# A graph-attention layer with layernorm: VectorE's order in the edge loop is changed, and both ends are rewritten

### What is the reference?

```python
q = (x[src] @ qW).reshape(e, 4, 24)
k = (x[dst] @ kW).reshape(e, 4, 24)
v = (x[dst] @ vW).reshape(e, 4, 24)
exp_s = jnp.exp(jnp.clip(jnp.einsum('ehd,ehd->eh', q, k), -10.0, 10.0))
norms = jax.ops.segment_sum(exp_s, src, num_segments=6250)[src]
w = exp_s / (norms + 1e-08)
res = jax.ops.segment_sum(w[:, :, None] * v, src, num_segments=6250).reshape(6250, 96)
y = x + (x + res)
out = (y - mean(y)) / sqrt(var(y) + 1e-5)        # over the 96 features
```

### Which lines change?

In every iteration m VectorE's order is now: build the one-hot tile of m+2; weight v of m-1; add up the five results of m-2; then multiply q by the landed k of m, reduce, clip; then the sort unit. Before, the product of m stood first, and the additions were spread between the others. (In the last iterations the weighting stands behind the additions, and the registers with the block numbers are loaded one iteration earlier.) At the start, `src` is loaded in two parts, x has four buffers in place of two, the first projection stands behind the counts on TensorE, and the constants are made in `count`. At the end GpSimd keeps the division alone; the mean and variance come from bn_stats on VectorE in place of GpSimd's subtraction, ScalarE's squares and two reductions; the root and the scales are taken for two chunks at a time; and VectorE writes the last three blocks.

```diff
-        project_after = {"mark0": (0,), "count": (1,), "base0": (2, 3), "sel0": (4,), "table": (5, 6)}
+        project_after = {f"tally{len(ROUNDS[0]) - 1}": (0,), "count": (1,), "base0": (2, 3), "sel0": (4,), "table": (5, 6)}
...
-            sp.dma_start(src_i[:, :], src.rearrange("(p c) -> p c", c=EC)).then_inc(s_src, 16)
+            src_rows = src.rearrange("(p c) -> p c", c=EC)
+            sp.dma_start(src_i[:, 0:GC[0]], src_rows[:, 0:GC[0]]).then_inc(s_src[0], 16)
...
-                if i + 2 < NPC:
+                if i + 4 < NPC:
                     sp.wait_ge(s_xt, 2 * i + 2)
-                    load_x(i + 2, xc[:, i % 2], s_x[i % 2])
+                    load_x(i + 4, xc[:, i % 4], s_x[i % 4])
...
@@ VectorE, tiles(m, mm, sorts); build, multiply, weigh, reduce and clip hold the instructions of before
+                build()
+                if not (isinstance(m, int) and m >= NBT):
+                    weigh()
                 if there(m - 2):
-                    blks = blocks_of(mybir.EngineType.DVE, m - 2)
                     dve.wait_ge(s_res, m - 2 + 1)
...
+                for u in range(U):
+                    add_up(u)
+                if isinstance(m, int) and m >= NBT:
+                    weigh()
+                multiply()
+                reduce()
+                clip()
                 if sorts:
-                    unit(*sorts, between=lambda i: add_up(3 + i))
-                else:
-                    add_up(3)
-                    add_up(4)
+                    unit(*sorts)
...
@@ GpSimd, the end
-            for i in range(NPC + 2):
-                if i < NPC:
...
-                if i >= 2:
-                    j = i - 2
-                    pool.wait_ge(s_mean, j + 1)
-                    nc.gpsimd.tensor_tensor(cent[j], acc[:, j * PC:(j + 1) * PC, 0:D],
-                                            mean[:, j, :].unsqueeze(2).to_broadcast([P, PC, D]),
-                                            ALU.subtract).then_inc(s_cent, 1)
+            for i in range(NPC):
+                pool.wait_ge(s_den, 1 if i == 0 else 2)
...
@@ ScalarE, the end
+            for j, (a, b) in enumerate(PAIRS):
+                act.wait_ge(s_var, j + 1)
+                nc.scalar.activation(std[:, a * PC:b * PC], var[:, a * PC:b * PC], ACT.Sqrt).then_inc(s_std, 1)
+                act.wait_ge(s_inv, j + 1)
+                for i in range(a, b):
+                    for k in range(PC if i < NPC - 1 else 4):
+                        n = i * PC + k
+                        last = nc.scalar.activation(yout[i][:, k, :], acc[:, n, 0:D], ACT.Identity,
+                                                    scale=inv[:, n:n + 1], bias=shift[:, n:n + 1])
...
@@ VectorE, the end: total(i) for each chunk, spread_of and scale_of for each of PAIRS = [(0, 2), (2, 4), (4, 6), (6, NPC)]
+            for a, b in ((0, PC), (PC, NB)):
+                link(nc.vector.tensor_scalar(den[:, a:b, :], acc[:, a:b, D:RW], 1e-8, None, ALU.add))
+                nc.vector.reciprocal(den[:, a:b, :], den[:, a:b, :]).then_inc(s_den, 1)
...
+                for n in range(i * PC, (i + 1) * PC):
+                    last = nc.vector.bn_stats(stats[:, n, :], acc[:, n, 0:D])
```

More of the change, by code:

```diff
@@ L242, in gnn @@
         den = sb("den", [P, NB, HEADS], f32)
[L243 to L246, removed]
+        stats = sb("stats", [P, NB, 6], f32)
+        both = sb("both", [P, NB], f32)
+        apart = sb("apart", [P, NB], f32)
+        var = sb("var", [P, NB], f32)
+        std = sb("std", [P, NB], f32)
+        inv = sb("inv", [P, NB], f32)
+        shift = sb("shift", [P, NB], f32)
         kv_m = kv[:, :, :, :].rearrange("p r u d -> p (r u d)")
@@ L252, in gnn @@
         stg = kv_m[:, 0:3 * 3 * CH].rearrange("p (i b d) -> p i b d", i=3, d=3 * D)
-        xc = acc_m[:, 0:2 * CH].rearrange("p (i b d) -> p i b d", i=2, d=D)
-        xT = [acc_m[0:D, 2 * CH + i * PC * P:2 * CH + (i + 1) * PC * P].rearrange("p (b n) -> p b n", n=P)
+        xc = acc_m[:, 0:4 * CH].rearrange("p (i b d) -> p i b d", i=4, d=D)
+        xT = [acc_m[0:D, 4 * CH + i * PC * P:4 * CH + (i + 1) * PC * P].rearrange("p (b n) -> p b n", n=P)
               for i in range(2)]
@@ L261, in gnn @@
         xe = end_bufs(steps_m[:, 0:2 * NPC * CH].bitcast(f32), 0)
-        cent = [acc[:, i * PC:(i + 1) * PC, 0:D] for i in range(NPC)]
         yout = end_bufs(kv_m, 0)
-        sq = [kv_m[:, i * CH:(i + 1) * CH].rearrange("p (b d) -> p b d", d=D) for i in (NPC, NPC + 1, NPC + 2)]
+        PAIRS = [(0, 2), (2, 4), (4, 6), (6, NPC)]
         ps_a = pb("ps_a", [P, 512], f32)
@@ L271, in gnn @@
         ps_p = ps_r + ps_t
-        s_x = [sem("s_x0"), sem("s_x1")]
+        s_x = [sem(f"s_x{i}") for i in range(4)]
         s_xe = [sem(f"s_xe{i}") for i in range(NPC)]
         s_two = sem("s_two")
-        s_sum = sem("s_sum")
-        s_mean = sem("s_mean")
-        s_vsum = sem("s_vsum")
         s_xl = sem("s_xl")
         s_w = sem("s_w")
-        s_src = sem("s_src")
+        s_src = [sem("s_src0"), sem("s_src1")]
         s_dst = sem("s_dst")
@@ L336, in gnn @@
         s_y = sem("s_y")
+        s_ylast = sem("s_ylast")
+        s_bn = sem("s_bn")
         s_out = sem("s_out")
@@ L410, in _ @@
             load_x(1, xc[:, 1], s_x[1])
+            sp.dma_start(src_i[:, GC[0]:EC], src_rows[:, GC[0]:EC]).then_inc(s_src[1], 16)
             sp.dma_start(dst_i[:, :], dst.rearrange("(p c) -> p c", c=EC)).then_inc(s_dst, 16)
+            for i in (2, 3):
+                load_x(i, xc[:, i], s_x[i])
             sp.wait_ge(s_xpad, 1)
@@ L433, in _ @@
                 else:
+                    sp.wait_ge(s_ylast, 1)
                     sp.dma_start(out[i * PC * P:(NB - 1) * P, :].rearrange("(b p) d -> p b d", p=P),
@@ L488, in transpose_x @@
             def transpose_x(i):
-                pe.wait_ge(s_x[i % 2], 16 * (i // 2 + 1))
+                pe.wait_ge(s_x[i % 4], 16 * (i // 4 + 1))
                 if i == 0:
@@ L496, in transpose_x @@
                     for j in range(a, b):
-                        xb = xlast[:, :] if i * PC + j == NB - 1 else xc[:, i % 2, j, :]
+                        xb = xlast[:, :] if i * PC + j == NB - 1 else xc[:, i % 4, j, :]
                         last = nc.tensor.transpose(ps_q[h][0:D, (j - a) * P:(j - a + 1) * P], xb, ident_f[:, :])
@@ L770, in _ @@
                                        iota_f[:, 0:P].unsqueeze(2).to_broadcast([P, P, SU])))
[L771 to L779, removed]
             dve.wait_ge(s_const, 1)
@@ L794, in mark @@
                 if i == 0:
-                    if g == 0:
-                        dve.wait_ge(s_src, 16)
+                    if g < 2:
+                        dve.wait_ge(s_src[g], 16)
                     link(nc.vector.tensor_scalar(t, s, 7, None, ALU.logical_shift_right))
@@ L831, in pair, with constants @@
                                                      ALU.add))
+            def constants():
+                link(nc.vector.tensor_scalar(last_p[:, :], part_f[:, :], float(NB - 1), float(-NB), ALU.is_equal, ALU.mult))
+                for k in range(NCH):
+                    nc.vector.tensor_scalar(rows_f[:, k:k + 1], part_f[:, :], float(k * P), None, ALU.add)
+                for k, (a, b) in enumerate(((P * 8 - 1, 0), (-P * 8, 1), (-P * 8, 0), (P * 8, 0))):
+                    nc.vector.tensor_scalar(times_f[:, k:k + 1], part_f[:, :], 0.0, float(a), ALU.mult, ALU.add)
+                    nc.vector.tensor_scalar(plus_f[:, k:k + 1], part_f[:, :], 0.0, float(b), ALU.mult, ALU.add)
+                link(nc.vector.tensor_scalar(last_p[:, :], last_p[:, :], 1.0, None, ALU.add))
+                nc.vector.tensor_scalar(weigh_h[:, :], ones_h[:, :], last_p[:, 0:1], None, ALU.mult)
+                link(nc.vector.tensor_copy(iota_d, iota_f[:, 0:T1].unsqueeze(2).to_broadcast([P, T1, KD])))
             def count(g):
@@ L835, in count @@
                 _, _, _, kst, _ = group_views(g)
+                if g == 0:
+                    constants()
                 dve.wait_ge(s_tev, TV0[g + 1])
@@ L1022, in pick @@
                     dve.wait_ge(s_acc0, 1)
+            coming = {}
             def tiles(m, mm, sorts):
@@ L1032, in add_up @@
                                                 ALU.add).then_inc(s_acc, 1)
[L1034 to L1050, removed]
+                def build():
+                    n, nm = m + 2, (mm + 2) % R
+                    if there(n):
+                        wait(dve, s_ot, n - 3)
+                        wait(dve, s_onf, n - 3)
+                        nc.vector.tensor_tensor(ohb[:, nm % 4, :, :], iota_t[:, :, :],
+                                                loc_s[:, bass.ds(n * U, U)].unsqueeze(1).to_broadcast([P, P, U]),
+                                                ALU.is_equal).then_inc(s_one, 1)
@@ new lines, in multiply @@
+                def multiply():
+                    n, nm = m, mm
+                    if there(n):
```

(124 more changed lines are left out.)

9 lines of the change are left out of this document (3 added, 6 removed).

### Where does the old version spend its time?

The page is one execution under the profiler, slowest core; times in us unless marked ns, Lnnn a source line. Parts: engine busy times, 40 slices in busy tenths (PEclk is TensorE's granted clock), DMA queues, the critical chain, the costliest instruction groups (busy, mean ns, idle before and its releaser), DMA issues.

```text
span 1586.5 us, 23400 instructions
## 1 busy us (share of the span) xinstructions
PE 1060.4 (67%) x6502; PEld 937.9 (59%) x6503; DVE 1023.3 (65%) x2846; ACT 670.7 (42%) x1464; POOL 946.8 (60%) x911
## 2 busy tenths in 40 slices
PE   7881577766778776778776566778765566565560
PEld 5661466655667655667676565666655566564550
DVE  8973975668867568967656676666443444454466
ACT  4750366622577522468642223676222222221225
POOL 1107276655676665766665676776666666666635
PEclk9995598856688866689776657888655666665675
DMA  4202022222222222222222222222422222222212
GB/s 130 78 0 75 21 65 66 63 55 57 58 67 61 64 62 58 63 63 63 61 66 58 65 69 58 66 66 63 122 63 67 62 67 62 67 62 64 62 38 61
DMA packets 68298, 100.62 MB, mean 63 GB/s; under 512 B 33522, under 2 KB 53874, under 8 KB 68204
## 3 DMA queue, kind: packets, MB, share of 16 engines
q0 software_dynamic: 42240, 86.56, 20.0%
q1 hardware_dynamic: 25964, 12.94, 2.8%
HBM read 92.23 MB, written 7.22 MB: 63 GB/s over the span
## 4 chain that ended last, share of the span: by engine, by line
PE 24%; another core or an unknown queue 24%; ACT 18%; DVE 16%; issue 13%; DVEq 2%; DMA 1%; ACTq 1%; POOL 0%; SPq 0%
ACT steps_m L672 11%; PE ps_r L620 7%; PE ps_q L608 7%; ACT oneh L723 3%; DVE acc L1031 3%; ACT onehT L717 2%; PE ps_a L594 2%; PE ps_b L594 2%; PE ps_t L629 2%; DVEq L392 2%; DVE prod L1039 1%; DVE place_m L940 1%; DMA acc<-in_x_dram 1%; DVE steps_m L800 1%
## 5 line engine op out<-in xcount | busy, mean ns | idle before, releaser
L466 POOL DMA_INDIRECT kv<-kv_table,dst_s x880 | 912.0, 1036 | 558.5 <-issue 508.1
L608 PE MATMUL ps_q<-qt,onehT 128*128 x1760 | 343.0, 364 | 291.5 <-ACT onehT L717 257.3
L608 PEld LDWEIGHTS ps_q<-qt,onehT 128*128 128x128 f32 x1760 | 312.4, 270 | 322.7 <-issue 321.0
L620 PE MATMUL ps_r<-wv,oneh 128*128 128x100 f32 x1760 | 335.3, 358 | 75.6 <-DVE wv L1046 57.6
L672 ACT ACTIVATE steps_m<-iota_f,pos_t 125x283 f16<-125x283 f32 (+4 forms) x778 | 323.4, 500 | 97.4 <-remote 73.0
L620 PEld LDWEIGHTS ps_r<-wv,oneh 128*128 128x128 f32 x1760 | 315.0, 271 | 81.8 <-DVE wv L1046 60.2
L717 ACT ACTIVATE onehT<-ps_t 128x640 f32<-128x640 bf16 x176 | 123.6, 703 | 549.2 <-remote 369.6
L1031 DVE TENSOR_TENSOR acc<-acc,ps_r 128x100 f32 x880 | 223.1, 254 | 123.0 <-remote 39.4
L1039 DVE TENSOR_TENSOR prod<-ps_q,kv 128x480 f32<-128x480 f32 x176 | 115.1, 654 | 192.0 <-remote 165.0
L594 PE MATMUL ps_a<-steps_m,place_m 125*128 125x283 f16 (+4 forms) x778 | 210.8, 305 | 31.2 <-issue 29.6
L594 PE MATMUL ps_b<-steps_m,place_m 125*128 125x283 f16 (+4 forms) x778 | 209.9, 303 | 22.5 <-issue 22.0
(11 more groups left out here) (185 smaller groups left out, 692.6 us busy)
## 6 DMA issues: line engine op xcount, KB each, us to landing
kv<-kv_table,dst_s POOLq DMA_INDIRECT x880
kv_table<-kv SPq DMA_DIRECT2D x7, 672.0 KB, 3.5
acc<-in_x_dram SPq DMA_DIRECT2D x6, 336.0 KB, 4.6
steps_m<-in_x_dram SPq DMA_DIRECT2D x6, 336.0 KB
out_dram<-kv SPq DMA_DIRECT2D x6, 336.0 KB
src_i<-in_src_dram SPq DMA_DIRECT2D x1, 415.0 KB
dst_i<-in_dst_dram SPq DMA_DIRECT2D x1, 415.0 KB
acc<-in_x_dram SPq DMA_DIRECT2D x1, 288.0 KB, 4.2
```

The lines of the kernel that those rows point to most:

```text
L466: nc.gpsimd.indirect_dma_start(kv[:, nm, u, :], None, kv_dram, bass.IndirectOffsetOnAxis(ap=dst_s[:, n * U + u:n * U + u + 1], axis=0)).th ...
L608: last = nc.tensor.matmul(ps_q[nm % 2][:, u * D:(u + 1) * D], onehT[:, nm % 2, u * P:(u + 1) * P], qt[:, bass.ds(blks[u], 1), :].rearrange ...
L620: last = nc.tensor.matmul(ps_r[nm % 2][:, u * RW:(u + 1) * RW], oneh[:, nm % 2, u, :], wv[:, nm % 2, u, :], start=True, stop=True)
```

### How long did it take before?

| | before |
|---|---|
| median of three runs | 1589.07 us |
| the profiled execution: its own time, its span | 1588.95 us, 1586.5 us |
| TensorE (matmul) busy, instructions | 1060.4 us (67%), 6502 |
| VectorE busy | 1023.3 us (65%), 2846 |
| ScalarE busy | 670.7 us (42%), 1464 |
| GpSimd busy | 946.8 us (60%), 911 |
| mean granted TensorE clock (share of full speed) | 0.711 |
| HBM read, written | 92.23 MB, 7.22 MB |

### Did it help?

Run time went up by 2.1%.

The changed kernel took 1622.57 us (median of nine, 1615.26 to 1624.54) beside 1588.55 us of the kernel before on the same chip (median of ten): 1.021 times, 95% interval 1.0189 to 1.0231. The profiled execution took 1622.01 us with a span of 1620.2 us.

What follows compares the result with a forecast made beforehand. The prediction took GpSimd's gathers to bound the edge loop and the end to be on the path; 6 us (loop) + 12 (end) + 1 (start) = 19 us won, giving 1570 us, 1546 to 1588 in 8 of 10 cases.

Steps and rivals of the forecast that it cites:

- 12 at the end: End of the kernel: 11 us given back from reciprocal to ScalarE's last output, plus perhaps 1 us in the last iterations.
- In the edge loop the gathers set the pace.: Edge loop: GpSimd's gathers bound it, ten per 15.26 us; VectorE's slack does not make a gather shorter.
- I count 6 us won in the loop.: Edge loop: 6 us won from some 84 us in which GpSimd waits for a group's sort or a buffer.
- Product, reduction and clip now follow each other directly, each waiting for the one before.: VectorE in the edge loop: a cost set against buffers freed earlier by the earlier weighting; no size of its own.
- The way to be slower that it named: Woven-in sort: later product delays clip, exponential, TensorE's q by 0.4 us in most of some 100 iterations; 40 us, 1610 us; slower: 0.12.
- That gives back 11 us, and the last iterations perhaps 1.: End: 36.3 us from reciprocal to ScalarE's last output become about 25, giving 11 us; last iterations perhaps 1 us more.
- the 12 assumed: End: GpSimd's seven divisions at about 1.5 us each, stretched by VectorE beside it to perhaps 12 us.
- where 19 was reckoned: End: VectorE's sum and statistics end some 19 us after the first division.
- The 2.4 us a chunk: End: VectorE's sum and statistics for one chunk, some 2.4 us by estimate.
- where 5 was reckoned: End, after the statistics: variance, root, scale and outputs still queued on ScalarE (0.27 us each) add 5 us.
- 1 us at the start.: Start: first part of `src` lands some 3 us before 7.78, but constants return later on the same engine; 1 us won.

### Why was the prediction wrong?

The forecast was 1570 us, 6 us won in the edge loop, 12 at the end and 1 at the start. Measured were 1622.57 us: 37.9 us lost in the loop, 4.2 us won at the end, nothing at the start.

**The main cause.** The change puts VectorE's instructions in an order in which VectorE itself takes longer for the same work, and in the first 121 iterations, where the sort of the next group runs on it too, VectorE sets much of the pace: 36.0 of the 37.9 us were lost there. With the old order put back alone, and the new ends kept, the kernel took 0.9949 times the kernel before, where the change took 1.021. Two things make the new order longer, each shown by a run that changed it alone. The five additions stand in a row, and each waits for the one before: 0.40 us apart, where the instruction behind an addition starts after 0.17 us if it doesn't wait for it. With the old order kept and only the additions put in a row, the kernel went from 0.9949 to 1.0029 times the kernel before. In the new order with the registers loaded behind the weighting, taking four additions out of the row gave more, 1.0127 to 1.0011; but that also parted product, reduction and clip and put the product ahead of these additions. And the five registers are loaded at the front of an iteration, where after a piece of the sort VectorE has nothing left to do: one instruction of 1.18 us, 1.34 us with nothing running. Moved behind the weighting, the load took the changed kernel from 1.021 to 1.0127; moved to the front in the old order, it took the old loop with the new ends from 0.9949 to 1.0085.

By these runs the 2.6% between the two orders are 0.8% for the registers and 1.8% for the rest: 0.8 to 1.2% for the row, 0.6 to 1.0% for what goes with the product's move. Most of these steps compare ratios from different sessions, so they are good to some 0.3% each, and to some 0.6% for the old order with the load at the front. TensorE's clock is no rival for the whole: its mean granted clock in the first 121 iterations was 0.72 of full speed where it had been 0.73, and its matmuls were busy for 713.1 us there beside 706.7, 6 us of the 36.

**"In the edge loop the gathers set the pace."** This holds in the last 54 iterations alone: 397.3 us before, 399.2 after, ten gathers in 15.2 us in both. The forecast read its rhythm of ten gathers there, at 1344 to 1360 us, and took it for the whole loop. There even the idle time that the change made costs nothing: ahead of the one-hot tile VectorE was idle for 64 us in these iterations, and the pace stayed.

**"I count 6 us won in the loop."** This is the step that failed: 37.9 us were lost. It asked what VectorE's earlier weighting could give to GpSimd, and not what the new order costs VectorE. The wait before the product did go, from 192.0 us to 0.2; but 115.2 us came up before the one-hot tile, and the idle time before the additions rose from 123.0 to 208.0 us, most of it inside the row. VectorE's busy time rose as well, from 1018.3 us with the new ends and the old loop to 1094.7, with the same instructions in the loop. GpSimd's idle time, of which the forecast wanted to win a part, rose by 52 us.

**"Product, reduction and clip now follow each other directly, each waiting for the one before."** The forecast named this as a cost against its gain. It is the right kind of cost, not priced, and seen at the wrong place. For product and reduction it is 0.11 to 0.12 us each (0.68 to 0.69 us from start to start, 0.56 to 0.57 before). For the five additions, which the forecast didn't look at, it is 0.23 us each. The Trainium skill, page "VectorE: DVE Perf Modes", section "The DRAIN you can't avoid", states that eight copies with a semaphore after each take no longer than with one after the last. In this trace, where an addition waits for the semaphore of the addition just before it, the wait is not free: 0.40 us against 0.17 us from start to start, and here the measurement decides.

**The way to be slower that it named**, a later product that holds up the clip, the exponential and TensorE's next q, came close in size (40 us, beside 37.9 lost in the loop), but by luck for the most part: other mechanisms made more than half of it. With one-hot tile, weighting and first addition left in front of the product, and neither row nor early registers, 0.6% was lost against the new ends alone; with all five additions in a row, the product behind them took 1.0% more than the product first. So 0.6 to 1.0%, 10 to 16 us, goes with the product's move. In the first of these two, additions part product, reduction and clip; in the second they follow each other directly. Whether the loss is the late product itself, this direct sequence or, in part, the spread between sessions, no run told apart.

**In the woven iterations** the longer order costs less than its own length. Their shortest step went from 5.3 to 6.6 us, 1.3 us longer, and 71 of them would be 92 us; they lost 9.0. VectorE waits there ahead of the one-hot rows of the sort, by the code for TensorE's products of an earlier unit (the profile names no engine), and that wait shrank from 101.5 to 60.5 us. In the 38 iterations with pieces VectorE's gaps of over 0.15 us hardly shrank, 48 us before and 46 after: 21.8 us lost.

**"That gives back 11 us, and the last iterations perhaps 1."** The forecast wanted 11 us between the reciprocal and ScalarE's last output: 36.3 us before, 25 to come. It took 32.3, from 1583.96 to 1616.26 us. From the last addition's end the span took 40.7 us, and now 36.5: 4.2 us, with nothing in the last iterations. The timeline:

```profile
1583.96 0.33 DVE L1112 RECIPROCAL den<-den 128x28 f32<-128x28 f32 x1
...
1584.44 10.39 POOL L480 TENSOR_TENSOR acc<-acc,den 128x672 f32<-128x672 f32 x7 [27.32 <-DVE den L1112]
...
1591.06 1.21 DVE L1135 TENSOR_TENSOR var<-stats 128x14 f32<-128x14 f32 x1
...
1607.05 1.22 DVE L1128 BATCH_NORM_STATS2 stats<-acc 128x6 f32<-128x96 f32 x7
...
1609.04 5.12 ACT L737 ACTIVATE kv<-acc,shift,inv 128x96 f32<-128x96 f32 x14 [0.52 <-DVE shift L1148]
...
1614.06 0.20 ACT L732 ACTIVATE std<-var 128x7 f32<-128x7 f32 x1
1614.28 0.20 DVE L1147 RECIPROCAL inv<-std 128x7 f32<-128x7 f32 x1 [4.57 <-ACT std L732]
1614.72 1.54 ACT L737 ACTIVATE kv<-acc,shift,inv 128x96 f32<-128x96 f32 x4 [0.47 <-DVE shift L1148]
```

GpSimd's divisions took 10.39 us, near the 12 assumed. Two terms were too small. VectorE's statistics ended 23.8 us after the first division began (1608.27 less 1584.44), where 19 was reckoned. The 2.4 us a chunk in that term came from no run; the trace shows 0.84 us for a sum and 1.22 for its statistics, so that seven chunks are 14.4 us and the rest lies in the beginning and in the small operations between the chunks. Those on 14 columns were stretched at first, 1.21 us where 0.18 us is usual later, while GpSimd worked beside them. And ScalarE's last output ended 8.0 us after the statistics, where 5 was reckoned: an output with scale and shift takes 0.37 us from start to start (14 in 5.12 us) where 0.27 was reckoned from the old ones with a scale alone (14 in 3.81 us), and the last root waits in ScalarE's queue behind fourteen of them, so that VectorE stands idle for 4.57 us. The Trainium skill, page "ScalarE: Activation LUTs", section "What ACT_TABLE_LOAD costs", states that each per-partition operand adds about 93 ns to an activation; the trace agrees, with 0.09 to 0.10 us, though the function changed too, from a copy to an identity.

**"1 us at the start."** The marks did begin 3.03 us earlier, at 4.75 us in place of 7.78. VectorE then waited 3.12 us for the other index list, and the first product of the loop stands at 164.76 us, as before. Ahead of it VectorE is idle for 25.00 us (22.24 before) in the sort of the next group, for something that the profile doesn't name; in the run that kept the new start and put the old order back with the registers loaded first, this was 5.82 us, and the first product stood at 142.91 us. So one trace of each doesn't price the start. VectorE's timeline:

```profile
4.75 0.25 DVE L781 TENSOR_SCALAR tmp_i<-src_i 125x180 int32<-125x180 int32 x1
...
14.21 0.25 DVE L794 TENSOR_SCALAR src_i<-src_i 125x180 int32<-125x180 int32 x1 [3.12 <-DMA dst_i<-in_dst_dram]
...
160.14 0.21 DVE L841 SCALAR_TENSOR_TENSOR need_i<-ps_a,rest 128x49 int32<-128x49 f32 x1 [25.00 <-remote]
```

### What carries over to other kernels?

Before instructions of a busy engine are put in another order, add up the engine's own start-to-start times in the new order: work that stood between dependent instructions was hiding their waits, and here additions 0.40 us apart in place of 0.17 cost 0.8 to 1.2%, while the 192 us of waiting that went from before the product gave nothing back. Register loads belong behind work that the engine already holds; their place was worth 0.8 to 1.4% here. And a wait that goes from one row of the profile is won only if that wait set the pace in that stage; in this kernel the gathers did so in 54 of 176 iterations.

### What did the runs show of the hardware?

The load of five registers for one iteration is one instruction of 1.18 us on VectorE's queue (some 0.6 us in 43 of 176). It leaves VectorE idle for 1.34 us if nothing is queued ahead of it, and for 0.20 us behind a product and a weighting of 0.65 us each. VectorE's instructions overlap where the second doesn't wait for the first: one starts 0.17 us after an addition of 0.25 us, and 0.57 us after a product of 0.65 us. Busy time counts the shared part once, so it rises when the overlap goes: 1094.7 us with the change and 1018.3 us with the new ends and the old loop, for the same instructions of the same length (an addition 256 ns against 253, a product 651 against 653). The busier engine was not doing more. In the last iterations GpSimd's gathers came in tens with a pause of mostly 2.3 to 3.1 us between, before the change and after it; what the pause waits for was not tried.
